# FP32r parts instead of scaled float16 parts for the attention projections of a four-layer block on eight cores

**Profile.** One profiled execution on the slowest core, in us unless ns is written; L12 is line 12 of the kernel. 1 busy time (PEld: TensorE's weight loads), 2 busy tenths in 40 slices (PEclk: granted clock), 3 DMA queues, 4 the chain that ended last, 5 costly groups with the idle time before them and its releaser, 6 DMA issues.

```text
span 397.3 us, 7182 instructions; the slowest of 8 cores (391.7 to 397.3 us)
## 1 busy us (share of the span) xinstructions
PE 359.3 (90%) x2652; PEld 223.3 (56%) x2652; DVE 241.7 (61%) x658; ACT 218.0 (55%) x434; POOL 83.4 (21%) x101
## 2 busy tenths in 40 slices
PE   5796997899999998998999999997799999998894
PEld 5542465556555554446555556584246666665782
DVE  4879996988877766008346465657133554533684
ACT  4439456678777887425643324425142766652761
POOL 4348865000000010002433410023581000000000
PEclk9898999899999999999999999998989999999998
DMA  6992001100000049800499420000402000074430
GB/s 173 284 148 27 0 2 33 74 2 0 2 2 2 2 109 258 150 0 1 101 341 322 136 59 2 1 2 0 106 15 93 2 2 2 2 199 72 134 101 33
DMA packets 30329, 29.74 MB, mean 75 GB/s; under 512 B 9744, under 2 KB 20496, under 8 KB 30032
## 3 DMA queue, kind: packets, MB, share of 16 engines
q1 hardware_dynamic: 30288, 29.21, 28.6%
HBM read 28.08 MB, written 1.11 MB: 73 GB/s over the span
## 4 chain that ended last, share of the span: by engine, by line
PE 47%; issue 20%; DVE 16%; ACT 6%; POOL 3%; DMA 3%; SPq 2%; PEldq 1%; PEld 1%; POOLq 0%; DVEq 0%; ACTq 0%
PE banks L1705 10%; PE banks L1734 6%; PE banks L773 5%; PE banks L858 5%; DVE banks L1218 4%; PE banks L821 4%; PE banks L887 3%; PE banks L837 2%; PE banks L1699 2%; DVE late_a L1198 2%; PE banks L805 2%; PE banks L1722 2%; PE banks L1710 2%; DMA gains_and_biases_b<-in_bo 1%; PE banks L238 1%
## 5 line engine op out<-in xcount | busy, mean ns | idle before, releaser
L1218 DVE CUSTOM_DVE_ANT_0 banks<-banks,tri_a 128x512 f32<-128x512 f32 (+3 forms) x128 | 59.5, 520 | 18.7 <-PE banks L837 18.4
L1043 ACT ACTIVATE qkv_or_probs<-banks 128x512 f32<-128x512 f32 x128 | 62.5, 543 | 15.1 <-PE banks L821 13.9
L767 PE MATMUL banks<-qkv_or_probs,x_parts 128*128 128x512 f16 x180 | 43.7, 402 | 5.5 <-DVE late_b L1210 2.6
L238 PE MATMUL banks<-ident 128*128 128x128 f32 x273 | 38.9, 291 | 5.1 <-POOL ident L1431 4.5
L1705 PE MATMUL banks<-x_parts,gate_up_codes 128*128 128x512 f16 (+1 forms) x176 | 41.8, 380 | 0.0
L238 PEld LDWEIGHTS banks<-ident 128*128 128x128 f32 x273 | 33.0, 150 | 8.0 <-POOL ident L1431 4.5
L767 PEld LDWEIGHTS banks<-qkv_or_probs,x_parts 128*128 128x128 f16 x180 | 18.1, 102 | 30.4 <-issue 8.4
L284 POOL TENSOR_TENSOR norm_stats<-norm_stats,minus_half 128x1 f32<-128x1 f32 x13 | 7.7, 589 | 118.7 <-DVE norm_stats L279 118.7
L1218 DVE CUSTOM_DVE_ANT_0 banks<-banks,tri_b 128x512 f32<-128x512 f32 x32 | 21.6, 716 | 14.9 <-PE banks L837 14.9
L1705 PEld LDWEIGHTS banks<-x_parts,gate_up_codes 128*128 128x128 f16 (+1 forms) x176 | 16.1, 100 | 20.7 <-issue 4.8
L773 PE MATMUL banks<-ident,qp_a 128*128 128x128 f32 x128 | 20.9, 287 | 3.4 <-DVE qp_a L1218 1.8
(11 more groups left out here) (257 smaller groups left out, 748.9 us busy)
## 6 DMA issues: line engine op xcount, KB each, us to landing
wide<-in_down_q_t SPq DMA_DIRECT2D x20, 256.0 KB, 3.9
wide<-gate_up_b_parts SPq DMA_DIRECT2D x8, 352.0 KB, 6.4
wide<-in_gate_q_t SPq DMA_DIRECT2D x10, 256.0 KB, 4.9
wide<-in_up_q_t SPq DMA_DIRECT2D x10, 256.0 KB, 5.2
late_a<-in_Wqkv_t SPq DMA_DIRECT2D x2, 1024.0 KB, 10.2
x<-in_x SPq DMA_DIRECT2D x4, 256.0 KB, 4.0
late_a<-in_Wqkv_t SPq DMA_DIRECT2D x4, 256.0 KB, 4.1
late_a<-in_Wout_t SPq DMA_DIRECT2D x1, 1024.0 KB, 5.0
```

The lines of the kernel that those rows point to most:

```text
L238: pe.transpose(dst[:, 0:P], ident[:], ident[:])
L767: t = pe.matmul(dst, xs[:, k, i * P:(i + 1) * P], ws[:, k, g * D:(g + 1) * D], start=(n == 0), stop=(n == len(products) - 1))
L1043: act.activation(probs[:, p % PROB_RING, h, o:o + w], room(("T", head_unit(p, part, h)))[:, 0:w], ACT.Exp).then_inc(p_ready, 1)
L1218: t = dve.tensor_tensor_reduce(out=src[:, o:o + w], in0=src[:, o:o + w], in1=tri[:, S - w:], scale=-1.0, scalar=BIG, op0=ALU.add, op1=ALU. ...
```

**Timings so far.**

| what | value |
|---|---|
| median of 3 runs | 398.33 us (396.1 to 412.41) |
| profiled execution | 399.12 us |
| span of its slowest core (core 3) | 397.3 us |
| spans of the eight cores | 391.7 to 397.3 us |
| PE, PEld busy | 359.3 us (90%), 223.3 us (56%) |
| DVE, ACT, POOL busy | 241.7, 218.0, 83.4 us |

**Task.**

```python
x = x + attn_a(_layernorm(x))   # 32 heads of 16, causal, ALiBi
x = x + ffn(_layernorm(x))
x = x + attn_b(_layernorm(x))   # 32 heads of 16, causal in blocks of 64, biases
x = x + ffn(_layernorm(x))

# attn_a
qkv = jnp.einsum('bsd,ed->bse', hidden_states, Wqkv)
qkv = jnp.clip(qkv, -CLIP_QKV, CLIP_QKV)
q, k, v = jnp.split(qkv, [D_MODEL, 2 * D_MODEL], axis=-1)
q = _layer_norm(q, q_ln_w, q_ln_b)
k = _layer_norm(k, k_ln_w, k_ln_b)
scores = jnp.einsum('bqhd,bkhd->bhqk', q, k) * scale
scores = scores + slopes[None, :, None, None] * rel[None, None]
...
# attn_b
q = x @ Wq.T + bq      # k and v in the same way
...
# ffn: 4-bit codes with scales, plus a product of rank 32
w = (q.astype(jnp.float32) - Q_ZERO) * (scale * Q_STEP)[:, None]
y = jnp.einsum('bsh,oh->bso', x, w)
return y + LR_SCALE * (x @ A @ Bm)
```

**Modification.** The high and low parts of the attentions' weights, and of x ahead of the attentions, become fp32r (the high part is a copy rounded to fp32r, the low part the rest), so that the maxima, scales and their undoing go. ScalarE rounds each kind's weights when they have landed. The low parts of the query weights are subtracted by VectorE behind the first pair's clipping and statistics; those of the value weights stay on GpSimd. The evacuations are put in another order on ScalarE, ten slots for projected tiles become nine, fewer warm-up matmuls run ahead of the first projection, and memory is shared in another way (the heads' tiles take the place of the low weights; attention B's biases that of xn). The prefetch of attention B's weights in the first feed-forward layer works on six pieces, two of each kind, with no scale.

```diff
@@ -124,17 +129,19 @@
         down_b_dram = nc.dram_tensor("down_b_parts", (2, RANK, D), F32).ap()
         minus_half = sb("minus_half", [P, 2 * NT], F32)
         small = sb("small", [P, 64], F32)
-        gmax, rmax, wsc, c_qkv, a_scale, c_a = (small[:, i:i + 1] for i in range(6))
-        chunk_max = small[:, 8:32]
-
-        kind_rmax, kind_gmax, kind_scale, kind_undo = (
-            [small[:, 32 + 3 * i + o:33 + 3 * i + o] for o in range(3)] for i in range(4))
+        gmax, rmax, a_scale, c_a = (small[:, i:i + 1] for i in range(4))
+        chunk_max = small[:, 8:9]
         PROB_RING = 3
         TRI = NT * (NT + 1) // 2 * P
+        qkv_hi = sb_rounded("qkv_hi", [P, 3, NK, D])
         qkv_room = sb("qkv_or_probs", [P, PROB_RING * 2 * TRI], F32)
-        qkv_hi, qkv_lo = (qkv_room[:, part * NK * 3 * D // 2:(part + 1) * NK * 3 * D // 2].bitcast(F16)
-                          .rearrange("p (k n) -> p k n", k=NK) for part in range(2))
+        qkv_lo = sb_rounded("qkv_lo", [P, 3, NK, D])
+        heads_room = sb("qkv_lo_or_heads", [P, 3 * NK * D], F32)
+
+        KINDS = (1, 0, 2)
+        qkv_raw = heads_room[:].rearrange("p (o k n) -> p o k n", o=3, k=NK)
+        heads_rounded = qkv_lo[:].rearrange("p o k n -> p (o k n)")
         def arena(name, *specs):
...
@@ -240,8 +247,13 @@
         xn = sb("xn", [P, NT, D], F32)
-        x_parts = sb("x_parts", [P, 2, NK, S], F16)
+        wide_room = sb_rounded("x_wide_parts", [P, 2 * NK * S])
+        parts_room = sb("x_parts", [P, 2 * NK * S], F32)
+        wide_parts = wide_room[:].rearrange("p (c k s) -> p c k s", c=2, k=NK)
+        x_parts = parts_room[:, 0:NK * S].bitcast(F16).rearrange("p (c k s) -> p c k s", c=2, k=NK)
         x_hi, x_lo = x_parts[:, 0], x_parts[:, 1]
+        t4 = wide_room[:, NK * S:NK * S + 2 * S].rearrange("p (g s) -> p g s", g=2)
+        td4 = wide_room[:, NK * S + 2 * S:NK * S + 3 * S]
         norm_stats = sb("norm_stats", [P, 48], F32)
         norm_sems = {name: sem_all(name) for name in (
...
@@ -321,15 +334,24 @@
             def high(self, act, i, src):
                 act.wait_ge(norm_sems["xn_turned"], self.count(i))
-                act.activation(x_hi[:, :, i * P:(i + 1) * P], src.rearrange("p (k t) -> p k t", k=NK), ACT.Copy,
-                               scale=X_SCALE).then_inc(norm_sems["x_hi_done"], 1)
+                blocks = src.rearrange("p (k t) -> p k t", k=NK)
+                if self.is_wide:
+                    act.copy(wide_parts[:, 0, :, i * P:(i + 1) * P], blocks).then_inc(norm_sems["x_hi_done"], 1)
+                else:
+                    act.activation(x_hi[:, :, i * P:(i + 1) * P], blocks, ACT.Copy,
+                                   scale=X_SCALE).then_inc(norm_sems["x_hi_done"], 1)
             def low(self, dve, i, src):
                 dve.wait_ge(norm_sems["x_hi_done"], self.count(i))
-                dve.scalar_tensor_tensor(out=x_lo[:, :, i * P:(i + 1) * P],
-                                         in0=src.rearrange("p (k t) -> p k t", k=NK), scalar=X_SCALE,
-                                         in1=x_hi[:, :, i * P:(i + 1) * P], op0=ALU.mult, op1=ALU.subtract)\
-                    .then_inc(norm_sems["x_lo_done"], 1)
+                blocks = src.rearrange("p (k t) -> p k t", k=NK)
+                if self.is_wide:
+                    dve.tensor_tensor(wide_parts[:, 1, :, i * P:(i + 1) * P], blocks,
+                                      wide_parts[:, 0, :, i * P:(i + 1) * P].bitcast(F32), ALU.subtract)\
+                        .then_inc(norm_sems["x_lo_done"], 1)
+                else:
+                    dve.scalar_tensor_tensor(out=x_lo[:, :, i * P:(i + 1) * P], in0=blocks, scalar=X_SCALE,
+                                             in1=x_hi[:, :, i * P:(i + 1) * P], op0=ALU.mult, op1=ALU.subtract)\
+                        .then_inc(norm_sems["x_lo_done"], 1)
             def wait_high(self, pe, i):
...
             STEPS = PAIRS + 4
-            TMP = 6
+            TMP = 6 if is_b else 9
             K_RING = LAG + 2
             UNSCALE = int(HD ** 0.5)
             HALF = IP // 2
             DOWN = D // 4
             TABLE = HALF + DOWN
             FULL = I_FFN // P
-            local, (qp, late, q1, q2, k_t, o_s, attn, tri, tri_t, tri_u, ident_b, rows_bc, stats, *own) = arena(
+            local, (qp, late, o_s, tri, tri_t, tri_u, ident_b, stats, *own) = arena(
                 "b" if is_b else "a",
                 ("qp", [P, SHORT.rows if is_b else NT, H, ROWS], F32), ("late", [P, NT * H * HW + TMP * D], F32),
-                ("q1", [P, 2, S], F32R), ("q2", [P, 2, S], F32R), ("k_t", [P, K_RING, S], F32R),
-                ("o_s", [P, S], F32), ("attn", [P, NT, D], F32),
+                ("o_s", [P, S], F32),
                 ("tri", [P, S], BF16), ("tri_t", [P, 2, P], BF16), ("tri_t_swapped", [P, 2, P], BF16), ("ident_b", [P, P], BF16),
-                ("gains_and_biases", [P, 4, D], F32), ("stats", [P, 160], F32),
+                ("stats", [P, 160], F32),
                 *([] if is_b else
-                  [("slopes", [P, H], F32), ("slope_times_pos", [P, NT, H], F32), ("tiny", [P, TABLE], F32)]))
+                  [("gains_and_biases", [P, 4, D], F32), ("slopes", [P, H], F32), ("slope_times_pos", [P, NT, H], F32), ("tiny", [P, TABLE], F32)]))
+            q1, q2, k_t = (heads_rounded[:, first:end].rearrange("p (r s) -> p r s", s=S)
+                           for first, end in ((0, 2 * S), (2 * S, 4 * S), (4 * S, 8 * S)))
+            attn = heads_room[:, 8 * S:12 * S].rearrange("p (i d) -> p i d", i=NT)
             kp = wide[:].rearrange("p (i h d) -> p i h d", i=NT, h=H)
             tmp = late[:, 0:TMP * D].rearrange("p (u d) -> p u d", u=TMP)
...
@@ -728,44 +750,27 @@
                                         "attn": a_t_ready}[kind], i + 1)
                         return turn_room(*use)
-                    def turn_maxima(o):
-
-                        pe.wait_ge(qkv_stat, 7 * o + 2)
-                        pe.transpose(PV_BANK[:, o * P:(o + 1) * P], spread[o], ident[:]).then_inc(qkv_turned, 1)
-
-                    def project_first(u):
+                    def project(u):
                         i, g = PROJECTIONS[u]
-                        before.wait_ready(pe, max(i, SHORT.rows - 1))
+                        o = KINDS.index(g)
+                        if not is_b and u == 2:
+                            before.wait_ready(pe, 2)
+                        before.wait_high(pe, i)
                         dst = take(("project", u))
-                        for k in range(NK):
-                            if u == 0:
-                                pe.wait_ge(qkv_h, k + 1)
-                            for xs in (x_hi, x_lo):
-                                pe.matmul(dst, xs[:, k, i * P:(i + 1) * P], qkv_hi[:, k, g * D:(g + 1) * D],
-                                          start=(k == 0 and xs is x_hi), stop=False)
-
-                    def project_rest(u):
-                        i, g = PROJECTIONS[u]
-                        for k in range(NK):
-                            if u == 0:
-                                pe.wait_ge(qkv_l, k + 1)
-                            t = pe.matmul(room(("project", u)), x_hi[:, k, i * P:(i + 1) * P],
-                                          qkv_lo[:, k, g * D:(g + 1) * D], start=False, stop=(k == NK - 1))
-                        t.then_inc(proj, 1)
-
-                    def project(u):
-                        i, g = PROJECTIONS[u]
-                        before.wait_ready(pe, i)
-                        dst = take(("project", u))
-
-                        products = [(k, xs, qkv_hi) for k in range(NK) for xs in (x_hi, x_lo)] + \
-                                   [(k, x_hi, qkv_lo) for k in range(NK)]
-                        for n, (k, xs, ws) in enumerate(products):
-                            if not is_b and u in (KEYS, QK) and xs is x_hi:
-                                pe.wait_ge(qkv_h if ws is qkv_hi else qkv_l, KINDS.index(g) * NK + k + 1)
-                            t = pe.matmul(dst, xs[:, k, i * P:(i + 1) * P],
-                                          ws[:, k, g * D:(g + 1) * D], start=(n == 0), stop=(n == len(products) - 1))
+                        first_of_kind = not is_b and u in (0, KEYS, QK)
+                        for part, ws in ((0, qkv_hi), (0, qkv_lo), (1, qkv_hi)):
+                            if part == 1:
+                                before.wait_ready(pe, i)
+                            for k in range(NK):
+                                if first_of_kind and part == 0:
+                                    if ws is qkv_hi:
+                                        pe.wait_ge(qkv_h, o * NK + k + 1)
+                                    else:
+                                        pe.wait_ge(qkv_l[o], k + 1)
+                                t = pe.matmul(dst, wide_parts[:, part, k, i * P:(i + 1) * P], ws[:, o, k, :],
```

(175 more changed lines are left out.)

82 lines of the change are left out of this document (15 added, 67 removed).

**Predicted.** The prediction took the first attention's head as the bound, VectorE busy almost without a break from about 30 to 62 us. 398.3 - 5.4 - 1 + 3.4 + 0 = about 395.3 us; predicted 395.0 us, range 389.5 to 399.5.

**After the run.** Change in run time: -0.87%.

The changed kernel takes 394.81 us (median of 20 runs, 392.25 to 399.75) against 398.51 us for the kernel before (20 runs): a ratio of 0.9913, 95% interval 0.9885 to 0.9942, so 3.7 us less. The prediction was 395.0 us. Executions in which a core or a die lost more clock than the rest are left out of the ratios, and of the averages of spans given further down.

The account below looks back on a forecast made before the run.

Parts of the forecast that it names:

- The first pair: Head of attention A: first pair of projected tiles clipped at 23 us, against 30.93 us before.
- the second: Head of attention A: second pair starts at about 29 us, 5.4 us earlier, after four VectorE subtractions, 2.7 us in all.
- The give-back: Head of attention A: ScalarE evacuates pairs 2 and 3 behind head copies, VectorE waits 2 x 1.7 = 3.4 us.
- Contention: Head of attention A: with less GpSimd work beside it, VectorE may gain another 1 us.
- Where the query weights are subtracted: Head of attention A: four subtractions of 0.68 us go to VectorE, 2.7 us, leaving GpSimd, where one took 1.3 us.
- The way to the other side: Query projections wait for late low parts, key projections run at half clock, pairs 4 us later, bubbles kept: about 400 us.
- Fp32r's price: TensorE matmuls 393 ns against 380 ns in f16; may cost 0.5 to 1 us in attention B and the prefetch before.
- The feed-forward layer: First feed-forward stage loses the last, long subtraction ahead of its output: about 0.5 to 1 us back.

**Why the prediction was right, and which of its terms were off.**

**The main cause.** The kernel became 3.7 us faster (394.81 against 398.51 us, ratio 0.9913, 0.9885 to 0.9942) because the weights' maxima and scales left the front of the serial chain on VectorE that ends at the first scores of attention A. With only the twelve maxima and ScalarE's wait for them put back into the changed kernel, the first pair of projected tiles was clipped at 28.60 us as before the change, the first scores started at 67.8 us, not 61.0 us, and the kernel took 400.57 us, all of the gain and more. With the maxima back but without the wait, the first scores started at 66.2 us and the kernel took 399.05 us: most of it is VectorE's own work of 7.5 us, and less of it the wait.

**The first pair, right; the second came earlier than forecast.** The prediction expected the first pair of projected tiles to be clipped at 23 us, and the second, behind four subtractions of the query weights' low parts on VectorE, at about 29 us, 5.4 us earlier than before. The first pair came at 21.6 to 22.3 us on the four cores with four tiles, the second at 26.6 to 27.3 us. From pair to pair it is 4.8 to 5.0 us and not 6: clipping and statistics 2.4 us, the four subtractions 2.5 us (predicted 2.7). On core 3, from which the prediction had its dates, the second pair moved from 34.64 to 27.25 us, 7.4 us and not 5.4; on cores 1, 5 and 7 by 7.2, 5.8 and 8.0 us. This term was the one most mis-sized, and the 5.8 us of core 5 alone would hide it. (The 30.93 us that the prediction gives for the first pair before is the start of the pair's second tile; the pair starts at 30.09 us there.)

**The give-back, right.** The prediction said that ScalarE would evacuate the third and fourth pair (it calls them 2 and 3) too late, behind head copies that wait for VectorE itself, at 2 x 1.7 us. The trace has 1.60 and 1.88 us on each of the four cores, and with the evacuations ahead of the head copies both waits went and the kernel took 391.75 us, 3.1 us less. At the first scores 2.3 us of the 3.5 us came out.

**Contention, about right over the cores, and it depends on the core.** The prediction allowed 1 us for less GpSimd work beside VectorE. On core 5 VectorE needed 29.9 us from the second pair to the last low part of the heads before (32.70 to 62.6) and 31.1 us after (26.91 to 58.0), although 3.5 us of that are the new waits: 2.3 us came off the instructions. The same sum gives 0.2, 1.2 and 0.5 us on cores 1, 3 and 7, and 1.1 us on average. On core 5, 1.6 us is the second pair's clipping (2.56 to 0.97 us), 0.8 us the second step of the first pair's normalisation (two instructions, 3.27 to 2.46 us). The long forms are those beside which GpSimd subtracts weights; GpSimd before and after, core 5:

```profile
32.53 4.85 POOL L1418 TENSOR_TENSOR qkv_or_probs<-late_a,qkv_or_probs 128x512 f16<-128x512 f32 x4 [0.21 <-POOL qp_a L1484]
```

```profile
31.85 5.71 POOL L1363 TENSOR_TENSOR qkv_lo<-qkv_lo_or_heads,qkv_hi 128x512 fp32r<-128x512 f32 x4
```

Before, the second pair was clipped from 32.70 us, right behind the start of GpSimd's four; after, at 26.91 us, ahead of them. In the second case GpSimd subtracts in both, and what differs is who starts first: the step takes 3.2 to 3.5 us where GpSimd's subtractions start just before it or with it (38.68 against 38.67 us before; after, on core 1, 30.63 against 30.68 us) and 2.46 us where VectorE is 0.6 us ahead (31.26 against 31.85 us). No run isolates the contention. The Trainium skill, in "SBUF — State Buffer", section "Who interferes with whom", says that a VectorE instruction with two SBUF inputs contends with a GpSimd instruction that reads SBUF, and that in a mode that uses both ports whoever issues first has the shared pair for the whole instruction while the other is blocked; the trace agrees in that the same clipping of two tiles takes 0.75 to 0.97 us without and 2.52 to 2.67 us with GpSimd's subtractions beside it, and in that the order of the starts goes with the length.

Another 0.8 us on core 5 (0.6 us on core 1) was not in the prediction at all. From the end of the last low part to the first score maximum there were 3.8 us before (62.6 to 66.4) and 3.0 us after (58.0 to 61.0). Before, TensorE ended the projections late and then did its 52 warm-up transposes, to 63.72 us, when the heads had been ready for 1.1 us. The kernel before, TensorE, core 5:

```profile
33.74 0.39 PE L767 MATMUL banks<-qkv_or_probs,x_parts 128*128 128x512 f16 x1 [1.83 <-POOL qkv_or_probs L1418]
35.04 0.61 PE L767 MATMUL banks<-qkv_or_probs,x_parts 128*128 128x512 f16 x1 [0.91 <-POOL qkv_or_probs L1418]
36.33 0.61 PE L767 MATMUL banks<-qkv_or_probs,x_parts 128*128 128x512 f16 x1 [0.69 <-POOL qkv_or_probs L1418]
37.44 20.60 PE L767 MATMUL banks<-qkv_or_probs,x_parts 128*128 128x512 f16 x85 [0.51 <-POOL qkv_or_probs L1418]
57.88 5.84 PE L238 MATMUL banks<-ident 128*128 128x128 f32 x52
63.55 0.60 PE L773 MATMUL banks<-ident,wide 128*128 128x128 f32 x4
```

It ran without a gap from 37.44 us, and what put that start so late is GpSimd, which until then had fed it the query weights' low parts one by one. On cores 3 and 7 of the same kernel the projections ended at 56.3 and 53.7 us, and there the 3.0 us stood before the change already. The stretch from 34 to 42 us on core 5, before and then after (busy us and instructions by engine, granted clock, DMA share, GB/s):

```profile
34.00:42.00 8.00, 5.90 (x15) 1.94 (x15) 7.97 (x11) 4.59 (x8) 8.00 (x8) 0.57 0.06 2
```

```profile
34.00:42.00 8.00, 8.00 (x37) 6.64 (x36) 6.64 (x10) 1.78 (x3) 7.39 (x6) 1.00 0.00 0
```

TensorE was mostly at 1.2 GHz there before (0.57) and is at 2.4 GHz now (1.00). The Trainium skill, in "TensorE: Matmul & The Clock Gate", section "What's actually happening", calls the slow clock the default state that activity lifts; the trace agrees: granted 1.00 until 34 us, 0.50 from 35 to 41 us, when single matmuls had waited for GpSimd (the lines above), and 1.00 from 42 us, with the matmuls following each other without a gap.

**Where the query weights are subtracted, counted too low.** Moving these four subtractions from GpSimd to VectorE is worth more than the 2.5 us that it costs VectorE: with them on GpSimd again, and the rest of the change kept, the kernel took 401.53 us, 6.7 us more. There GpSimd's inverse roots stood behind the subtractions (VectorE waited 8.02 us) and TensorE, without work for 8.28 us, came back at half clock. The prediction counted this move as VectorE's cost and as less contention, and not as GpSimd's roots and TensorE's clock, which it frees.

**The way to the other side, not taken.** The prediction feared that the shorter warm-up would leave TensorE at half clock during the key projections. Its granted clock was 1.00 from 12 to 20 us on all four cores with four tiles.

**Fp32r's price, about right in attention B and hidden elsewhere.** The prediction gave 0.5 to 1 us to attention B and the prefetch. A projection of 12 matmuls takes 2.72 us there, where it took 2.59 us (the bias additions of core 5 follow each other at this distance), and attention B gives back 0.7 to 0.8 us. The prefetch's share isn't in the time: the first bias addition waits for the transfer of the biases in both kernels, before and then after, core 5:

```profile
284.69 2.73 DVE L1210 SCALAR_TENSOR_TENSOR late_b<-banks,small,gains_and_biases_b 128x512 f32<-128x512 f32 x4 [7.22 <-DMA gains_and_biases_b<-in_bo]
```

```profile
279.07 2.48 DVE L1195 TENSOR_TENSOR late_b<-banks,xn 128x512 f32<-128x512 f32 x4 [8.47 <-DMA xn<-in_bo]
```

In the head TensorE is not what ends last and the price vanishes. The weight load rose from about 100 to 188 ns and hid behind the matmul. The Trainium skill, in "TensorE: Matmul & The Clock Gate", section "Weight-path perf modes — Fast Weight Load (FWL) and DoubleRow", says that fast weight load is for inputs that are not FP32; the trace agrees, 188 against 100 ns.

**The feed-forward layer, as predicted.** The last subtraction ahead of the outputs of the first feed-forward layer fell from 1.82 to 1.23 us, 0.6 us (predicted 0.5 to 1).

**What the sum hides.** The prediction's terms for the head add up to 3.0 us. The first scores came 4.6, 5.0 and 5.4 us earlier on cores 1, 3 and 5, and only 2.9 us on core 7, the slowest in this execution. Two things held core 7 back. GpSimd's inverse roots stand behind its copies of the ALiBi slopes, whose transfer landed later there (the copies start at 28.7 us, and at 24.8 to 27.1 us on the other three), and VectorE waited for the roots, a wait that the other three do not have; GpSimd and VectorE, core 7:

```profile
28.72 0.41 POOL L1418 COPY wide<-stats_a 128x128 f32<-128x128 f32 x1 [6.15 <-DMA slopes_a<-in_alibi_slopes]
```

```profile
33.05 2.46 DVE L1183 SCALAR_TENSOR_TENSOR late_a<-late_a,stats_a,gains_and_biases_a 128x512 f32<-128x512 f32 x2 [2.17 <-POOL stats_a L1442]
```

And it lost some clock later (granted 0.93 from 150 to 200 us, where core 5 has 1.00): it ended 3.6 us after core 5 (391.9 against 388.3 us), and had been 1.8 us behind it at the first scores. Averaged over the executions the spans of the four-tile cores fell by 4.4 us (394.0 to 389.6 us), the time of the slowest core by 3.7 us. So the good match of the total owes something to chance: the head gained about 2 us more than forecast on three of four cores, and the slowest core gained less than the average.

**What to carry to other kernels.**

When work leaves the front of a serial chain, put a new date on every link behind it, and read each in-order engine's queue for an instruction that waits for the chain it feeds: here two evacuations behind head copies cost about 3 us, and moving them ahead of the copies took no work away. Work that moves from an idle engine to a busy one can pay if the idle engine is late rather than slow: count what waits behind that work (roots, matmuls and their clock), not only its own time. And read a date on more than one core before a term is called right or wrong: the second pair moved by 5.8 us on one core and by 8.0 us on another.

**What was not expected of the hardware.**

TensorE's clock fell under a drip feed, not only after a long stop: before the change, with single matmuls waiting 1.83, 0.91, 0.69 and 0.51 us for GpSimd's subtractions, it was granted 0.57 from 34 to 42 us on core 5, though busy for 5.90 us of them by the records. And a two-element statistic on VectorE (128x2) took 0.17 us, but 0.99 us in one place, with the two evacuations moved ahead, where GpSimd was subtracting a head's low part.
